# Pairwise-interaction kernel (DLRM tower): Gram matmuls cut into eight units and spread between other matmuls

## The edit

- `gram` of a tile is cut from two halves of 32 program matmuls into eight units of 8 (16 rows of the trace each). Only unit 0 waits for the tile's features and for `flip` of the tile before. `s_gram` counts eight per tile, so `flip` still waits for the whole tile.
- `look` can be done in two halves of 12 matmuls, `layer1` and `layer2` in single blocks. Waits stand ahead of the first half and reports behind the last.
- PE's order in the loop puts one unit of the Gram between two halves of a look or between two blocks of a layer, from after turn 0 to the middle of the third look of a tile. `layer3` moves from after turn 2 to ahead of it.
- DVE at an even t: `put_y` of the batch goes ahead of `flip` and `pick`; at an odd t both one-hots go ahead of `flip`, where one did.
- ACT: `pick` moves from the middle of the tile to just before the `copy_hot` of the tile's last look.
- The last tile but one's Gram is split 4 + 4 units around a block of `layer1`; the last tile's eight units stand together.

```diff
-HALVES = 2
-GB = 2
-PB = G // HALVES // GB
+GB = 4
+PB = G // GB
+UNITS = 8
+UG = G // UNITS
...
-            def look(k, table):
+            def look(k, table, halves=(0, 1)):
                 at = LOOK_AT[k] + table
-                wait(pe, s_x_hot, at)
-                pe.wait_ge(s_hot, at + 1)
+                if 0 in halves:
+                    wait(pe, s_x_hot, at)
+                    pe.wait_ge(s_hot, at + 1)
...
-            def gram(t, half):
-                if half == 0:
+            def gram(t, u):
+                if u == 0:
                     pe.wait_ge(s_x_fetch, FIRST[t + 1])
                     pe.wait_ge(s_x_hot, LOOK_AT[t // 2 + 1])
                     pe.wait_ge(s_x_dense, t + 1)
-                wait(pe, s_flip, Q * t)
-                for c in range(GB * PB):
-                    bank, at = GB * half + c // PB, c % PB * 2 * NJ
+                    wait(pe, s_flip, Q * t)
+                for c in range(u * UG, u * UG + UG):
+                    bank, at = c // PB, c % PB * 2 * NJ
...
                 turn(t, 0)
                 gram(t - 1, 0)
                 if t % 2 == 1:
-                    look(k, 0)
+                    b = (t - 3) // 2
+                    look(k, 0, (0,))
+                    gram(t - 1, 1)
+                    look(k, 0, (1,))
                     turn(t, 1)
-                    gram(t - 1, 1)
-                    look(k, 1)
-                    if t >= 3:
-                        layer1((t - 3) // 2, 0)
+                    gram(t - 1, 2)
+                    look(k, 1, (0,))
+                    gram(t - 1, 3)
+                    look(k, 1, (1,))
+                    gram(t - 1, 4)
+                    if b >= 0:
+                        layer1(b, 0, (0,))
+                    gram(t - 1, 5)
+                    if b >= 0:
+                        layer1(b, 0, (1,))
                     turn(t, 2)
-                    look(k, 2)
+                    gram(t - 1, 6)
+                    look(k, 2, (0,))
+                    gram(t - 1, 7)
+                    look(k, 2, (1,))
                     turn(t, 3)
...
                 else:
-                    look(k, 4)
+                    b = t // 2 - 2
+                    look(k, 4, (0,))
+                    gram(t - 1, 1)
+                    look(k, 4, (1,))
                     turn(t, 1)
-                    if t >= 4:
-                        layer2(t // 2 - 2)
-                    look(k, 5)
+                    if b >= 0:
+                        layer2(b, (0,))
+                    gram(t - 1, 2)
+                    if b >= 0:
+                        layer2(b, (1,))
+                    gram(t - 1, 3)
+                    look(k, 5, (0,))
+                    gram(t - 1, 4)
+                    look(k, 5, (1,))
+                    gram(t - 1, 5)
+                    if b >= 0:
+                        layer3(b)
                     turn(t, 2)
-                    gram(t - 1, 1)
-                    if t >= 4:
-                        layer3(t // 2 - 2)
-                    look(k, 6)
+                    gram(t - 1, 6)
+                    look(k, 6, (0,))
+                    gram(t - 1, 7)
+                    look(k, 6, (1,))
                     turn(t, 3)
                     turn_pairs(t - 2, t // 2 - 1)
                     turn(t, 4)
...
             def flip(t):
-                dve.wait_ge(s_gram, HALVES * (t + 1))
+                dve.wait_ge(s_gram, UNITS * (t + 1))
...
-                if t % 2 == 0:
-                    if t >= 4:
-                        relu2(t // 2 - 2)
-                    made = make_hot_until(made, made + 1)
+                if t % 2 == 0 and t >= 4:
+                    relu2(t // 2 - 2)
+                made = make_hot_until(made, made + 1)
+                if t % 2 == 0 and t >= 4:
+                    put_y(t // 2 - 2)
                 flip(t - 1)
                 pick(dve, copy, t - 1, RECTS[0::2], 0)
-                if t % 2 == 1:
-                    made = make_hot_until(made, made + 1)
-                elif t >= 4:
-                    put_y(t // 2 - 2)
...
                     copy_fetch(t, 2)
-                    pick(act, copy, t - 1, RECTS[1::2], 1)
                     copy_hot(k, 6)
                     copy_fetch(t, 3)
                     copy_pairs(t - 2)
                     copy_fetch(t, 4)
+                    pick(act, copy, t - 1, RECTS[1::2], 1)
                     copy_hot(k, 7)
                     copy_pairs(t - 1)
```

More of the change, by code:

```diff
@@ L283, in turn @@
                 last.then_inc(s_turned, 1)
-            def look(k, table):
+            def look(k, table, halves=(0, 1)):
                 at = LOOK_AT[k] + table
-                wait(pe, s_x_hot, at)
-                pe.wait_ge(s_hot, at + 1)
[L290 to L293, removed]
-                        last = pe.matmul(p_hot[:, 0:WIDE], parts[:, table, part, v, :], onehot[:, at % RING, v, :],
-                                         start=(part == 0 and v == 0), stop=(part == 2 and v == VC - 1))
-                last.then_inc(s_looked, 1)
-            def gram(t, half):
-                if half == 0:
+                if 0 in halves:
+                    wait(pe, s_x_hot, at)
+                    pe.wait_ge(s_hot, at + 1)
+                    if k < 2:
+                        pe.wait_ge(s_part[2], table + 1)
+                products = [(part, v) for part in range(3) for v in range(VC)]
+                for half in halves:
+                    for part, v in products[12 * half:12 * half + 12]:
+                        last = pe.matmul(p_hot[:, 0:WIDE], parts[:, table, part, v, :], onehot[:, at % RING, v, :],
+                                         start=((part, v) == products[0]), stop=((part, v) == products[-1]))
+                if 1 in halves:
+                    last.then_inc(s_looked, 1)
+            def gram(t, u):
+                if u == 0:
                     pe.wait_ge(s_x_fetch, FIRST[t + 1])
@@ L325, in turn_pairs, with layer1 @@
                 last.then_inc(s_pp, 1)
-            def layer1(b, part):
+            def layer1(b, part, blocks=(0, 1)):
                 n = width(b)
[L329 to L334, removed]
+                if 0 in blocks:
+                    pe.wait_ge(s_pe, BATCHES[b][-1] + 1)
+                    if b < len(BATCHES) - 2 or part == 0:
+                        wait(pe, s_r1, 2 * b + part)
+                    else:
+                        pe.wait_ge(s_x_hot, LOOK_AT[-1])
+                if (b, part, blocks[0]) == (0, 0, 0):
                     pe.wait_ge(s_weights, 16 * LOADS)
                     pe.wait_ge(s_w1, 1)
-                for at, m in enumerate(PARTS[part]):
+                for at in blocks:
+                    m = PARTS[part][at]
                     for c in range(K1):
@@ L341, in layer1, with layer2 @@
                                          start=(c == 0), stop=(c == K1 - 1))
-                last.then_inc(s_l1, 1)
-            def layer2(b):
+                if 1 in blocks:
+                    last.then_inc(s_l1, 1)
+            def layer2(b, blocks=(0, 1)):
                 n = width(b)
-                wait(pe, s_y, b)
-                for m in range(M2):
+                if 0 in blocks:
+                    wait(pe, s_y, b)
+                for m in blocks:
                     for c in range(K2):
@@ L352, in layer2 @@
                                          start=(c == 0), stop=(c == K2 - 1))
-                last.then_inc(s_l2, 1)
+                if 1 in blocks:
+                    last.then_inc(s_l2, 1)
             def layer3(b):
@@ L439, in _ @@
             turn(t, 0)
-            gram(t - 1, 0)
-            gram(t - 1, 1)
-            layer1(pair, 0)
+            for u in range(UNITS // 2):
+                gram(t - 1, u)
+            layer1(pair, 0, (0,))
+            for u in range(UNITS // 2, UNITS):
+                gram(t - 1, u)
+            layer1(pair, 0, (1,))
             turn(t, 1)
@@ L453, in _ @@
             turn(t, 4)
-            gram(t, 0)
-            gram(t, 1)
+            for u in range(UNITS):
+                gram(t, u)
             last_layer1_dense((0, 1))
```

13 lines of the change are left out of this document (6 added, 7 removed).

## The program it belongs to

```python
# B = 2048 samples, D = 128, 26 embedding tables, ids (2048, 26)
e = stack([tbl_f[ids[:, f]] for f in range(26)], axis=1)            # (B, 26, 128)
c = concatenate([dense[:, None, :], e], axis=1)                     # (B, 27, 128)
g = einsum('bfd,bgd->bfg', c, c)[:, TRIU_I, TRIU_J]                 # (B, 351), pairs i < j
h = concatenate([dense, g, dense], axis=1)                          # (B, 607)
h = maximum(h @ W_top1 + b_top1, 0)                                 # (B, 512)
h = maximum(h @ W_top2 + b_top2, 0)                                 # (B, 256)
y = h @ W_top3                                                      # (B, 1)
```

## The kernel as it stood

| what | value |
|---|---|
| median of 3 runs | 631.68 us (629.87 to 633.77) |
| profiled execution: time, span | 628.1 us, 626.3 us |
| granted TensorE clock, mean | 0.858 of full speed |
| busy: PE, PEld | 447.9 us (72%), 370.6 us (59%) |
| busy: DVE, ACT, POOL | 215.4 us (34%), 133.6 us (21%), 285.6 us (46%) |
| DMA packets | 13664, 31.06 MB, mean 50 GB/s |

### Its profile

How to read it: one execution, slowest core, us unless ns; L and a number is a source line. 1 busy time by engine, 2 the same in 40 slices (tenths; PEclk the granted TensorE clock), 3 DMA queues, 4 the chain that set the end, 5 groups by cost and what they waited for, 6 DMA issues and landing times.

```text
span 626.3 us, 10481 instructions
## 1 busy us (share of the span) xinstructions
PE 447.9 (72%) x4388; PEld 370.6 (59%) x4388; DVE 215.4 (34%) x703; ACT 133.6 (21%) x293; POOL 285.6 (46%) x295
## 2 busy tenths in 40 slices
PE   0973101857769695888788696887688696999886
PEld 0752101646657574767567575676567575887775
DVE  5981000423515134332515125232515125523313
ACT  4830000112212112121212112121212112233211
POOL 7887773365444546264534646264544645000000
PEclk9986555888769798897979898896979798999997
DMA  8652121012111211012111121012111111000000
GB/s 283 223 176 54 51 54 30 18 52 66 28 30 31 73 37 43 18 43 64 36 29 30 49 62 44 22 39 64 34 36 29 43 37 38 10 1 2 2 1 1
DMA packets 13664, 31.06 MB, mean 50 GB/s; under 512 B 5545, under 2 KB 6194, under 8 KB 13490
## 3 DMA queue, kind: packets, MB, share of 16 engines
q0 software_dynamic: 9216, 18.89, 11.6%
q1 hardware_dynamic: 4402, 11.50, 5.5%
HBM read 30.36 MB, written 0.01 MB: 48 GB/s over the span
## 4 chain that ended last, share of the span: by engine, by line
PE 60%; issue 22%; DVE 7%; another core or an unknown queue 4%; POOL 3%; ACT 1%; DMA 1%
PE p_hot L294 26%; PE pgram L310 15%; PE ph L340 8%; DVE late L514 5%; PE pmix L351 4%; PE p_fetch L282 4%; POOL emb L262 3%; DVE onehot L495 1%; DMA emb<-tbl,ids_sb 1%; PE pmix L324 1%; ACT xt L579 1%; DVE pairs L474 1%; DVE y_sb L474 0%; PE pgram L384 0%
## 5 line engine op out<-in xcount | busy, mean ns | idle before, releaser
L262 POOL DMA_INDIRECT emb<-tbl,ids_sb x288 | 284.8, 989 | 246.9 <-PE p_fetch L282 152.1
L294 PE MATMUL p_hot<-onehot,parts 128*128 128x256 bf16 x1536 | 208.7, 297 | 24.2 <-issue 22.0
L495 DVE TENSOR_SCALAR onehot<-ids,row_of 128x256 bf16<-128x256 int16 x512 | 108.8, 297 | 278.6 <-PE p_hot L294 177.7
L294 PEld LDWEIGHTS p_hot<-onehot,parts 128*128 128x128 bf16 x1536 | 159.9, 106 | 65.6 <-issue 30.8
L310 PE MATMUL pgram<-xt 128*64 128x52 f32 x2048 | 109.5, 244 | 119.0 <-issue 118.2
L310 PEld LDWEIGHTS pgram<-xt 128*64 128x64 f32 x2048 | 93.1, 157 | 136.1 <-issue 134.2
L579 ACT ACTIVATE xt<-p_hot 128x256 f32<-128x256 f32 x64 | 39.3, 614 | 326.2 <-PE p_hot L294 249.0
L514 DVE STREAM_TRANSPOSE late<-pgram 32x832 f32<-32x832 f32 x64 | 66.9, 1046 | 79.0 <-remote 52.4
L579 ACT ACTIVATE xt<-p_fetch 128x512 f32<-128x512 f32 (+1 forms) x80 | 54.5, 681 | 17.0 <-PE p_fetch L282 8.3
L282 PE MATMUL p_fetch<-ident,emb 128*128 128x128 f32 x288 | 46.3, 280 | 6.9 <-DMA emb<-tbl,ids_sb 2.9
L340 PE MATMUL ph<-late,w_sb 128*128 128x256 f32 (+1 forms) x180 | 42.8, 374 | 2.3 <-ACT h L633 1.8
(11 more groups left out here) (49 smaller groups left out, 106.0 us busy)
## 6 DMA issues: line engine op xcount, KB each, us to landing
emb<-tbl,ids_sb POOLq DMA_INDIRECT x288
emb<-tbl SPq DMA_DIRECT2D x8, 512.0 KB
ids<-ids_hot SPq DMA_DIRECT2D x8, 512.0 KB
dense_sb<-dense_t SPq DMA_DIRECT2D x1, 1024.0 KB, 7.0
w_sb<-w1p SPq DMA_DIRECT2D x1, 768.0 KB
w_sb<-w SPq DMA_DIRECT2D x1, 512.0 KB
w_sb<-w1a SPq DMA_DIRECT2D x1, 256.0 KB
w1b_sb<-w1b SPq DMA_DIRECT2D x1, 256.0 KB
```

The source lines that it names most:

```text
L262: pool.indirect_dma_start(out=emb[:, i % PLACES, n, :], out_offset=None, in_=tables[f], in_offset=bass.IndirectOffsetOnAxis(ap=ids_sb[:, t ...
L294: last = pe.matmul(p_hot[:, 0:WIDE], parts[:, table, part, v, :], onehot[:, at % RING, v, :], start=(part == 0 and v == 0), stop=(part == ...
L495: last = dve.tensor_scalar(onehot[:, at % RING, v, :], ids_16[:, k % 2, table, :], row_of[:, v:v + 1], None, ALU.is_equal)
```

## A guess before measuring

PE's stalls under POOL's gathers were taken to bound the kernel. Gains of 4 + 2 + 1 - 1 = 6 us a pair over 6.0 pairs, plus 2 once, make 38; forecast 594 us, range 552 to 634.

## Measured

Run time went down by 4.6%.

The changed kernel takes 610.52 us (median of 4 runs, 598.47 to 653.4) against 631.53 us before (median of 4, 629.87 to 633.77). The ratio is 0.954, with a 95% interval from 0.9417 to 0.9663, so the change made the kernel faster by 3 to 6%. The ratio rests on the two fastest of the changed kernel's four runs (598.47 and 606.8); it leaves out 614.24, which is the profiled execution (span 612.4, mean clock 0.869), and 653.4, which is slower than every run of the kernel before. By the medians the gain is 3.3%, and the two traces differ by 626.3 - 612.4 = 13.9 us where the ratio stands for 29.

The account below looks back on a forecast made before the run.

Parts of the forecast that it names:

- What bounds: PE's unexplained stalls, nearly all ahead of Gram matmuls: a pair of tiles costs 47.2 us without gathers, loses 24.4 with them.
- Short stalls: PE stalls after some 54 rows of a Gram burst where only four gathers run; 16-row units gain 4 us a pair.
- Long stalls: PE stalls until long rows of gathers end, 14.6 us a pair; long matmuls replacing short ones there gain 2.
- `put_y` ahead: At `turn_pairs` the 2.6 us wait goes, but `flip` starts later and turn 4 waits; gain 1 us a pair.
- More blocks: A pair has 16 Gram blocks instead of 4, each entry 0.15 us; loss 1 us a pair, bounded 0 to 3.6.
- First stall: The 55 us half Gram at the start: about 60 rows pass either way, some now looks and turns; gain 2 us once.
- Last tiles: At the end no gathers run and nothing stalls, so the change was taken to cost or gain 0.
- The signs: Right if no unit stalls at four gathers, pair near 65 us, "issue" also at looks and turns, first stall past 100.
- The load is fixed: Rival: gathers and PE's rows share one path, neither count changes, so stalls only move to looks; 632 us, chance 0.16.
- The Gram's bursts feed the long stalls: Rival: Gram bursts also cause long stalls; half gone gives 562 us (chance 0.17), all gone near 520 (0.06).
- The picks end on the path: Rival: a late report of PE's last unit makes `turn_pairs` wait 8.1 us a pair; 647 or 671 us, chance 0.09.
- The dense burst is the best form: Rival: stalls stay and block entries cost 1.8 us a pair, 11 in all; 643 us, chance 0.05.

Follow-up runs that it names:

- plain DMAs: Each indirect gather on POOL replaced by a plain DMA of the table's first 128 rows from SP: kernel before 425.98 us (0.6736), changed kernel 439.77 (0.6987).
- the paced gathers: POOL writes an unused 128 x 256 tile after each gather and waits for it: changed kernel 507.23 us (0.7887), kernel before 517.29 (0.8078).
- the 256-column filler: Unused tile of 256 columns that POOL writes after each gather, gathers 1.55 us apart; kernel before with `put_y` ahead of `flip`: 496.15 us (0.7883).
- 128 columns: Kernel before with `put_y` ahead of `flip`, POOL writing an unused tile of 128 columns after each gather, gathers 1.44 us apart: 586.68 us (0.9276).

## Review

### Why the prediction was right, and where its sizes were off

- **What bounds.** It took a pair at 47.2 us without gathers and 24.4 lost to them. The kernel before with plain DMAs has pairs of 47.3 us. Right, and shown.
- **Short stalls, +4 a pair.** They went, as said. With no stalls the changed kernel's pair is 49.4, so with gathers it loses 66.6 - 49.4 = 17.2, against 71.4 - 47.3 = 24.1 before: 6.9 recovered. The long stalls gave 2.3 of it (next point). The 4.6 that are left are for the short ones, the looks that follow them and what `put_y` gave: near the forecast, though found as a rest and not measured by itself.
- **Long stalls, +2.** Take the stretch from turn 0 to layer2 in the even tile, and from turn 0 to the Gram behind turn 1 in the odd one. In the timeline shown they take 280.01 - 267.94 = 12.07 us and 315.19 - 301.92 = 13.27. As means of the five pairs they take 12.20 + 11.32 us after and 14.62 + 12.52 before; with plain DMAs, where nothing stalls, 4.92 + 5.08 and 5.60 + 5.76. So long stalls cost 15.8 us a pair before and 13.5 after: 2.3 saved, the size that was forecast. But that is luck. In the three middle pairs 15.7 to 17.1 are left, so nothing was gained; in the two short ones 9.2 and 9.6, and there the row of gathers is broken. The stall ends with its row of gathers, as the forecast argued. That long matmuls in the place of short ones save 2 us in each pair is not what happened.
- **`put_y` ahead, +1.** The rows say 2.6 gone at `turn_pairs` and 2.53 + 0.58 back at turn 4 and the second `turn_pairs`. The forecast named turn 4's wait and gave it no price. Alone the edit is worth 0 (0.9996). But it priced the edit against the old order: with the units, and without it and the new place of ACT's `pick`, there are 36.1 us of waits.
- **More blocks, -1.** Mis-sized: 12 units more a pair at 0.24 us are 2.9. It took 0.15 for an entry from Grams behind a turn, and bounded it by 0.3; a unit between half looks adds an entry to the look as well. It also let PE's stalls hide a part; the plain DMAs show 2.1 a pair net of the 9.0 us of `put_y` waits that the changed order saves there.
- **First stall, +2 once.** It came out at -1.6. The stall itself ends later than before, 116.91 against 109.94, because its row of gathers does, behind a late report of 23 us that the trace before doesn't have at that place.
- **Last tiles, 0.** They cost 8.5: 57.20 - 50.68 = 6.5 in the sixth pair (504.64 to 561.84, against 527.06 to 577.74), where the long stall by the last gathers is 4.0 longer and entries make most of the rest; and 1.7 at `layer1`, which waits 3.5 us for `relu1` where it waited 1.8.
- **The sum.** The traces differ by 13.9 us, 24 less than the 38 that were counted. Start and end make 12 of the 24. The forecast charged the gain to 6.0 pairs and five show it, another 6; and a pair gained 4.8 in place of 6, the last 6.
- **The signs.** No Gram unit stands where four gathers run in the timeline shown, a pair is 66.6 where "near 65" was said, and the first stall ends past 100. That "issue" would stand ahead of looks and turns as much as of the Gram came half: 27.2 us at looks, none at turns, 66.1 at the Gram.
- **The rivals.** "The load is fixed" fell with the paced gathers. "The Gram's bursts feed the long stalls" fell with the changed trace: 13.5 of 15.8 us are left. "The picks end on the path" didn't happen: `turn_pairs` waits 1.3 us for `pairs` in all, the last tile aside. "The dense burst is the best form" is right without stalls (425.98 against 439.77) and wrong with them. The Trainium skill, "Perfetto Trace Analysis", section "Matmul Optimizations", wants matmuls in back-to-back batches because the engine scales its power with utilization: these two runs agree with the batches and not with the reason, for the mean granted clock is 0.986 in both, and under dense gathers it is the other way round, since the burst is what stands.

What stays open is by which path POOL's gathers delay PE. The traces show the late reports, the slow feed and the distance at which both end, and that plain DMAs from SP are free of it. Transfers of PE's instructions are not what it stands for in the first long stall of the kernel before: from 57.0 to 109.9 us the trace has no transfer but those of the gathers (1185 packets), and PE goes on at 109.94 without one. The Trainium skill, "DMA: Bandwidth & Descriptors", section "SWDGE vs HWDGE vs iDMA", says that DMAs issued from POOL have their descriptors computed by software and put into rings in SBUF, while those from SP have them made by hardware and never touch that path. The two queues above agree with the split; no run here tells whether the rings, or something else that POOL does in a gather, is what stands PE, and a plain DMA from POOL as often as the gathers wasn't tried. Why the changed kernel's runs lie so far apart (598 to 653) isn't settled either; its start, where a report can be 23 us late, is a place that could do it, but no run tells.

### What to carry to other kernels

When PE stands for nothing that the profile names, look at what another engine issues without a break at that time, and space that out before rearranging PE: 0.3 us between gathers was worth 19 to 21%, the rearrangement 3 to 6%, and the units nothing on top of the spacing. Cutting bursts into small units costs at every entry, so price it from a stretch without stalls, in both blocks that it separates, and price an edit against the order that the other edits make. Count the stretches that will not gain, start and end, before multiplying a gain by the number of loops.

### What the runs showed of the hardware

- PE's feed and its semaphore reports suffer from indirect gathers on POOL 1.25 to 1.35 us apart and hardly at 1.55: 82 to 89 us of waits against 8.4, one report 23 us late.
- In the long stall, rows of the Gram start at multiples of about 0.70 us: 2.11 us lie between 88.56 and 90.67, then 2.78 and 1.41 between the next ones. What makes the step isn't known.
- The one-hot columns of DVE took 354 ns with the 256-column filler on POOL against 297 before, 309 with 128 columns. They are off the path here; that the filler causes it is only argued.
- After a stall the same half look takes 2.74 us against 1.48, and the kernel with plain DMAs has a mean granted clock of 0.986 against 0.858. So a stall is paid for a second time, behind it. The half look of 2.74 us ran at a granted clock of 0.50 (1.2 of 2.4 GHz), after PE had stood for 4.38 us.
